# First layer's last protein quarter: products of 128 columns in place of 64

**Profiler page.** One profiled execution on the slowest core, in us unless ns is written; L12 is line 12 of the kernel. 1 busy time (PEld: TensorE's weight loads), 2 busy tenths in 40 slices (PEclk: granted clock), 3 DMA queues, 4 the chain that ended last, 5 costly groups with the idle time before them and its releaser, 6 DMA issues. The chain is left out here.

```text
span 2252.9 us, 48349 instructions
## 1 busy us (share of the span) xinstructions
PE 1768.2 (78%) x11055; PEld 1519.2 (67%) x11055; DVE 1463.0 (65%) x6046; ACT 1255.6 (56%) x3198; POOL 1185.7 (53%) x1844
## 2 busy tenths in 40 slices
PE   6967798896655540899999998477866579999995
PEld 5956688884443340799999998345864357878884
DVE  6965899966876651344444443798238977777776
ACT  5765999953443320556656655344446656655554
POOL 5865777740577777355555555788546520002220
PEclk9989999985555555899999999688986879999998
DMA  4021444422222144322222221773752100000004
GB/s 155 0 76 50 126 121 122 122 62 67 67 81 81 53 137 91 83 75 74 75 78 75 76 77 36 228 224 112 147 123 61 51 1 0 0 0 0 0 0 150
DMA packets 247581, 177.99 MB, mean 79 GB/s; under 512 B 93415, under 2 KB 213541, under 8 KB 247468
## 3 DMA queue, kind: packets, MB, share of 16 engines
q1 hardware_dynamic: 230060, 142.71, 23.6%
q0 software_dynamic: 17408, 34.00, 4.6%
HBM read 123.76 MB, written 54.97 MB: 79 GB/s over the span
## 5 line engine op out<-in xcount | busy, mean ns | idle before, releaser
L1597 POOL DMA_INDIRECT choices<-y,small x288 | 286.1, 993 | 220.5 <-ACT y L1627 150.2
L1279 POOL DMA_INDIRECT sorted_tokens<-work x256 | 249.6, 975 | 138.2 <-issue 77.5
L1660 PEld LDWEIGHTS banks<-w,hidden 128*128 128x128 f32 x2304 | 268.1, 192 | 5.5
L1660 PE MATMUL banks<-w,hidden 128*128 128x128 f32 x2304 | 268.5, 275 | 0.0
L1710 PEld LDWEIGHTS banks<-small 128*128 128x128 f32 x1536 | 193.2, 191 | 62.1 <-issue 32.2
L1710 PE MATMUL banks<-small 128*128 128x128 f32 x1536 | 225.3, 283 | 11.8 <-ACT small L1744 8.6
L1791 POOL COPY work_again<-small 128x128 f32 x128 | 38.3, 299 | 349.5 <-DVE small L1774 349.5
L388 PE MATMUL banks<-ident,small 128*128 128x128 f32 x640 | 119.6, 305 | 121.7 <-ACT small L375 77.4
L1701 PE MATMUL banks<-ab_tiles,small 128*128 (+1 forms) x768 | 210.2, 384 | 1.0 <-DVE small L1974 1.0
L1627 ACT ACTIVATE y<-y,small 128x128 f32<-128x128 f32 x288 | 92.3, 391 | 196.3 <-DVE y L1568 196.3
L375 ACT ACTIVATE small<-small 128x128 f32<-128x128 f32 x384 | 161.7, 483 | 32.4 <-POOL small L352 31.2
(11 more groups left out here) (267 smaller groups left out, 4562.7 us busy)
## 6 DMA issues: line engine op xcount, KB each, us to landing
small<-L_conv_protein_pair SPq DMA_DIRECT2D x128, 256.0 KB
rows<-sorted_tokens SPq DMA_DIRECT2D x72, 262.0 KB, 2.8
ab_tiles<-choices SPq DMA_DIRECT2D x32, 512.0 KB, 3.9
work_again<-L_conv_protein_pair SPq DMA_DIRECT2D x32, 512.0 KB, 7.5
x_tiles<-x SPq DMA_DIRECT2D x32, 256.0 KB, 3.7
work<-x SPq DMA_DIRECT2D x32, 256.0 KB, 2.8
after_mixture<-x_tiles SPq DMA_DIRECT2D x32, 256.0 KB, 2.2
work_again<-after_mixture SPq DMA_DIRECT2D x32, 256.0 KB, 2.7
```

The source lines that it names most:

```text
L1279: pool.indirect_dma_start(out=self.sorted, out_offset=bass.IndirectOffsetOnAxis(ap=where[:, u // BATCH, u % BATCH * G + t, k:k + 1], axis= ...
L1597: pool.indirect_dma_start(out=self.out, out_offset=bass.IndirectOffsetOnAxis(ap=where[:, u, t:t + 1], axis=0), in_=y[:, u % 4, t, :], in_o ...
L1660: last = pe.matmul(out[:, t * P:(t + 1) * P], hidden[:, u % 2, h, t * P:(t + 1) * P], w2[:, u % 2, h * P:(h + 1) * P], start=h == 0 and t ...
```

**Timings so far.**

| | us |
|---|---|
| device time, median of 3 runs | 2243.78 (2243.34 to 2256.92) |
| span of the profiled execution (its own device time is not listed apart from the three) | 2252.9 |
| TensorE busy with matmuls, of the span | 1768.2 (78%) |
| TensorE busy with weight loads | 1519.2 (67%) |
| VectorE, ScalarE, GpSimd busy | 1463.0, 1255.6, 1185.7 |
| mean granted TensorE clock | 0.856 |

**Computes.**

```python
pp = _ln(protein_pair, ln_w)                                  # (1, 256, 256, 128)
ab1 = sigmoid(z @ gw1) * (z @ w1 + b1) * z_mask               # (1, 256, 64, 64)
pp = sigmoid(pp @ gw2) * (pp @ w2 + b2)                       # (1, 256, 256, 64)
block1 = einsum('bikc,bkjc->bijc', pp, ab1)                   # protein sums
block2 = einsum('bikc,bjkc->bijc', ab2, cp)                   # compound sums
out = g * (_ln(block1 + block2, lnc_w) @ ws + bs) * z_mask
```

**Modification.** A product of the first layer's last quarter whose channel is not the last of its bank also runs over the next channel's 64 columns; the second half of its output lies where the next product then writes its own result. The weights, the number of products, the waits and the eighth product of each bank stay as they are.

```diff
             if raw_pairs and c % 8 < 7:
 
                 return pe.matmul(chip.banks[:, 4 + c // 8 % 4, c % 8 * NC_:(c % 8 + 2) * NC_], plane[:, c // 4 % 4, c % 4, :],
                                  chip.planes()[:, c:c + 2, kc * NC_:(kc + 1) * NC_], start=True, stop=True)
+            if not raw_pairs and q == quarters - 1 and c % 8 < 7:
+
+                return pe.matmul(chip.banks[:, 4 + c // 8 % 4, c % 8 * NC_:(c % 8 + 2) * NC_], by_channel(q)[:, c, :],
+                                 chip.ab[:, kc * NC_:(kc + 1) * NC_, 0, c:c + 2].rearrange("p j c -> p c j"),
+                                 start=True, stop=True)
             return pe.matmul(chip.banks[:, 4 + c // 8 % 4, c % 8 * NC_:(c % 8 + 1) * NC_],
                              plane[:, c // 4 % 4, c % 4, :] if raw_pairs else by_channel(q)[:, c, :],
                              chip.planes()[:, c, kc * NC_:(kc + 1) * NC_] if raw_pairs else chip.ab[:, kc * NC_:(kc + 1) * NC_, 0, c],
                              start=True, stop=True)
```

**Outcome.** Change in run time: +0.35%.

The kernel became slower. Over 20 executions each, the median went from 2246.94 us (2243.05 to 2260.12) to 2257.4 us (2254.48 to 2262.98); the ratio on record is 1.0035, with a 95% interval of 1.0021 to 1.005 (4.7 to 11.2 us); the two medians alone would give 1.0047. The means are 2248.84 and 2258.03 us, 9.2 us apart. The forecast was 2232.

What follows compares the result with a forecast made beforehand. The prediction took TensorE alone to bound the first layer's last products. There 13.9 us would replace 26.2, and the gain of 12.2 us, taken off the median time, gave 2232 us, with a range of 2226 to 2241.

Steps and rivals of the forecast that it cites:

- the tail: First layer's last quarter: 128 matmul records back to back after the last protein block, TensorE alone setting the time, 26.17 us.
- The clock: In the last quarter's products, mostly 128-column operands would hold TensorE's clock at 1.00 instead of 0.50.
- The size of a record: In the last quarter's products, a wide record would take 109 ns, as in the second layer, against 204 ns before.
- the stride as a risk: Last quarter's wide reads 512 bytes apart, clock at half: 112 records at 408 ns, 2267 us; slower by over 1%: 0.03.
- The time saved: In the last quarter's products, 13.9 us would replace 26.2, a gain of 12.2 us.
- What follows the tail: In the 15 us behind the last quarter's products, little more gain: TensorE busy 2.68 us, a kept clock soon lost.

**Why the prediction was wrong.**

**Main cause.** The change makes 112 of the tail's 128 matmul records take 219 ns instead of about 111 to 114, because their 128 columns lie 512 bytes apart in `ab`. The tail is 26.6 us with the clock at 1.00, where the kernel before needs 14.5 us in most of its executions. With the wide products left as they are but reading 128 columns that lie side by side, a record took 113 ns, the tail 14.55 us, and the kernel 2243.24 to 2249.76 us, as fast as before (ratio 0.9999).

**The clock.** The prediction said that wide products would hold it at full. In the profile of the kernel after it was 1.00 to the end of the tail, so this step came out. It was worth little, since most executions of the kernel before seem to hold it too: 15 of its 20 took 2243.05 to 2249.21 us, the other five 2256.92 to 2260.12.

**The size of a record.** The prediction took 109 ns for a wide record from the second layer, whose wide products read columns that lie side by side. That is the step that failed: this layer's operand is strided, and its wide record measured 219 ns, at the same clock and with weights of the same shape. By the column that is 219 / 128 = 1.71 ns, and 64 such columns would take 110 ns, as long as the narrow record takes anyway (111), so there was no room left to widen into; this is an estimate. The prediction named the stride as a risk, but only together with a clock at half. Its 109 ns is also a little low for the second layer itself, whose banks of 16 records start 1.78 us apart, 111 ns a record.

The trace of the kernel before held a hint. In the compound sums both layers turn the planes of `ab` on TensorE, the first with a stride of 512 bytes and the second with none. The timeline of before, TensorE, both with the clock at 1.00, the first layer and then the second:

```profile
178.73 1.34 PE L778 MATMUL banks<-ident,ab_tiles 128*128 128x128 f32 x8
179.91 1.95 PE L792 MATMUL banks<-work 128*128 128x128 f32 x16
```
```profile
1578.15 1.04 PE L778 MATMUL banks<-ident,ab_tiles 128*128 128x128 f32 x8
1579.03 1.17 PE L792 MATMUL banks<-work_again 128*128 128x128 f32 x9
```

From start to start the eight turns take 179.91 - 178.73 = 1.18 us with the stride and 1579.03 - 1578.15 = 0.88 us without. In the turns the planes are loaded as weights (a load took 256 ns at the median with the stride, 141 without), so this shows that such columns are slow to read, and not what they cost as a moving operand. The Trainium skill, page "SBUF — State Buffer", section "Door 1: The DMA port swizzle (why `[64,N]` ≈ `[32,N]`)", states that consecutive accesses within one 16-byte line of the memory run at full bandwidth and that each access that crosses to a new line pays; by it neighbouring columns 512 bytes apart pay every time. The traces agree: 219 ns with the stride against 113 without.

**The time saved.** The prediction set 26.2 us as the tail of the kernel before and took the 12.2 it hoped to save off the median time of 2243.78. This is the second step that failed, as the profiled execution was one of the rarer kind. Another profile of the unchanged kernel, at 2243.82 us, shows the same 128 records in 14.54 us with the clock at 1.00. A sign of this stood in the table: the profiled span was 2252.9 us and the median time 2243.78. So there were no 12 us to be had in most executions, and the change costs about 12.1 (26.61 - 14.54) in those. With 15 of the 20 executions of before in that earlier group of times, that makes 0.75 x 12.1 = 9.1 us in the mean; measured were 9.2. So close a match is partly luck: the interval of the ratio reaches from 4.7 to 11.2 us.

**What follows the tail.** The prediction expected little from a clock that is still up when the tail ends. That held: in the kernel after the clock is lost in the pause behind the tail, 0.54 from 520 to 530 us and 0.50 from 530 to 560.

**What to carry to other kernels.**

A matmul's operand may be widened for nothing behind its weight load only if the wider read is as fast: look at how the columns lie in memory and price the record from a row with the same stride, not only the same shape. And before a stretch's cost in one profile is taken as what there is to save, set the profiled execution's span beside the median time: here they were 2252.9 and 2243.78 us, and the stretch in the profile was the rarer case.

**What the runs showed of the hardware.**

- A strided f32 operand costs nothing visible at 64 columns and about doubles the record at 128: with the clock at 1.00 and weight loads of 128 columns, records of 64 columns 512 bytes apart take 111 ns (18 in 2.00 us), records of 128 such columns 219 ns, and records of 128 columns side by side 113 ns.
- Back-to-back narrow products kept the clock that they had after their first bank or two: at 1.00 it stayed to the end (14.54 us), and once it had fallen to 0.50 there it did not come back while they ran (26 us), with TensorE's busy share at full in both. With five more matmuls in the 1.16 us pause ahead of them no execution of twelve took over 2250 us, where 16 of 62 without took over 2252; that this is no chance is likely and not certain.
